# GpSimd's order in the attention units, a bank free at the addition, and late keys and values projected at the end of the mixtures

**Profile.** One profiled execution on the slowest core, in us unless ns is written; L12 is line 12 of the kernel. 1 busy time (PEld: TensorE's weight loads), 2 busy tenths in 40 slices (PEclk: granted clock), 3 DMA queues, 4 the chain that ended last, 5 costly groups with the idle time before them and its releaser, 6 DMA issues.

```text
span 2294.4 us, 39078 instructions
## 1 busy us (share of the span) xinstructions
PE 2051.6 (89%) x15561; PEld 1521.1 (66%) x15561; DVE 1252.2 (55%) x2725; ACT 738.5 (32%) x1481; POOL 507.5 (22%) x739
## 2 busy tenths in 40 slices
PE   7898799968989999986996799989999999998787
PEld 3556688834559999963553366658867776775587
DVE  5565122167784222237667988767724454554586
ACT  3441111134321111123433344222234433332553
POOL 2222200064433100026232332200000000000365
PEclk9998899969998999988998999999999999998799
DMA  2003677411005399931101111573200000000000
GB/s 97 2 2 118 253 287 278 179 48 45 16 8 211 134 327 340 329 126 47 56 2 37 74 74 74 193 300 149 92 1 1 1 1 1 1 20 1 1 18 22
DMA packets 64040, 227.38 MB, mean 99 GB/s; under 512 B 13810, under 2 KB 38898, under 8 KB 48755
## 3 DMA queue, kind: packets, MB, share of 16 engines
q1 hardware_dynamic: 59252, 212.29, 25.7%
q0 software_dynamic: 4608, 12.59, 1.7%
HBM read 183.43 MB, written 41.42 MB: 98 GB/s over the span
## 4 chain that ended last, share of the span: by engine, by line
PE 75%; DVE 11%; issue 5%; POOL 4%; ACT 3%; DMA 2%; SPq 0%; DVEq 0%; POOLq 0%; ACTq 0%
PE bank L1248 14%; PE bank L1262 7%; PE bank L880 5%; PE bank L1835 5%; PE bank L1776 5%; PE bank L457 4%; PE bank L480 4%; PE bank L417 3%; PE bank L138 3%; PE bank L938 3%; PE bank L948 3%; PE bank L873 2%; PE bank L453 2%; PE bank L2231 2%; PE bank L920 1%
## 5 line engine op out<-in xcount | busy, mean ns | idle before, releaser
L1248 PE MATMUL bank<-block_T,expert_w 128*128 128x128 f32 (+1 forms) x2352 | 279.6, 277 | 1.6 <-issue 1.6
L1248 PEld LDWEIGHTS bank<-block_T,expert_w 128*128 128x128 f32 (+1 forms) x2352 | 271.0, 189 | 14.0 <-issue 9.3
L1450 DVE TENSOR_TENSOR hidden<-silu,bank 128x256 f32<-128x256 f32 x202 | 78.5, 389 | 282.9 <-ACT silu L1338 282.7
L155 POOL TENSOR_SCALAR ln_var_eps<-ln_mean_var 128x1 f32<-128x1 f32 x128 | 31.6, 247 | 847.0 <-DVE ln_mean_var L150 846.7
L1338 ACT ACTIVATE silu<-bank 128x256 f32<-128x256 f32 x202 | 72.3, 358 | 403.0 <-PE bank L1248 403.0
L188 DVE SCALAR_TENSOR_TENSOR x_residual<-bank,gates,x_residual 128x256 f32<-128x256 f32 x80 | 38.7, 483 | 225.1 <-PE bank L491 93.3
L1534 POOL DMA_INDIRECT gathered<-sorted_y,pos_int x48 | 48.5, 1011 | 476.0 <-DMA sorted_y<-block_out 464.4
L1262 PE MATMUL bank<-expert_w,hidden 128*128 128x256 f32 (+1 forms) x588 | 141.6, 383 | 0.0
L610 DVE TENSOR_REDUCE row_max<-bank 128x4 bf16<-128x512 f32 x192 | 122.8, 681 | 17.9 <-PE bank L439 17.2
L1723 PE MATMUL bank<-phiT,x_normed_T 128*128 128x512 f32 x256 | 123.0, 625 | 0.0
L138 PE MATMUL bank<-identity,x_normed 128*128 128x128 f32 x256 | 57.1, 311 | 73.2 <-DVE x_normed L163 35.3
(11 more groups left out here) (283 smaller groups left out, 4105.2 us busy)
## 6 DMA issues: line engine op xcount, KB each, us to landing
expert_w<-in_L_experts SPq DMA_DIRECT2D x39, 1536.0 KB, 9.0
expert_w<-in_L_experts SPq DMA_DIRECT2D x23, 2176.0 KB, 8.5
combine_exp_rows<-slot_logits SPq DMA_DIRECT2D x16, 1024.0 KB, 3.8
expert_w<-in_expert_w SPq DMA_DIRECT2D x11, 1024.0 KB, 7.2
dispatch<-combine_exp_rows SPq DMA_DIRECT2D x10, 1024.0 KB, 5.4
block_rows<-sorted_x SPq DMA_DIRECT2D x62, 128.0 KB, 8.5
sorted_y<-block_out SPq DMA_DIRECT2D x62, 128.0 KB, 8.7
slot_logits<-combine_exp_rows SPq DMA_DIRECT2D x6, 1024.0 KB, 4.8
```

Of the source, the lines that this page charges most:

```text
L1248: mm = t.matmul(c.banks[o][0:m, at:at + P], w[:, col:col + m], x_in[:, k, :], start=k == 0, stop=k == KD - 1)
L1450: v.tensor_tensor(self.hid[s % 2][0:m, gr[0]:gr[0] + len(gr), :], self.silu[number % 2][0:m, 0:size].rearrange("p (c t) -> p c t", t=P), c ...
```

**Starting point.**

| what | value |
|---|---|
| time, median of 3 | 2296.79 us (2296.03 to 2297.73) |
| profiled execution | 2295.61 us; span 2294.4 us |
| busy: TensorE, VectorE, ScalarE, GpSimd | 2051.6, 1252.2, 738.5, 507.5 us |
| chain that ended last | TensorE 75%, VectorE 11%, issue 5%, GpSimd 4% |
| first attention, 18 to 197 us | TensorE busy 158.95, VectorE 111.13 us, granted clock 0.99 |
| second attention, 495 to 683 us | TensorE busy 162.04, VectorE 146.50 us, granted clock 0.94 |
| third attention, 1032 to 1220 us | TensorE busy 152.27, VectorE 126.66 us, granted clock 0.95 |
| end of the second mixture, 1003 to 1032 us | TensorE busy 19.45 us, granted clock 0.77 |

**Reference program.**

```python
x = x + tanh(g_xattn[n]) * xattn_n(layernorm(x), ctx, ctx, ...)     # n = 0, 1, 2: the change
x = x + tanh(g_ffn[n]) * ffn_n(layernorm(x), ...)                   # n = 0, 1: mixtures, top 1 and top 2

def xattn(query, key, value, ...):           # 16 heads of 16, 16 batches of 128 x 128
    Q, K, V = query @ Wq + bq, key @ Wk + bk, value @ Wv + bv
    scores = Q @ K.T                          # n = 1: + relative_time, and masked with -inf
    attn = softmax(scores / 4)
    return (attn @ V) @ Wo + bo

def ffn(x, ...):                              # n = 0, 1
    choose 1 or 2 of 8 experts for each token; y = (silu(x @ gate) * (x @ up)) @ down
```

**Change tried.**

- In the second and third attentions the keys of groups 2 and 3 and the values of group 2 (four pieces of each) are no longer projected inside the attention, but behind the mixture's last block. They get buffers of their own, which lie where the mixture's expert weights are, so ScalarE, VectorE and GpSimd begin there only after the last block that used those buffers. The values' third buffer gets its zeros anew each time.
- `o_projected`'s bank is free for TensorE when x has been updated (`added`), where before it was free after the variance.
- GpSimd adds the output bias of a batch one unit earlier and ahead of the tail's steps, and makes the mask bias one unit earlier, behind the tail's steps.
- The stage after the third attention gets its first row of slot weights in two halves, the second loaded after the first has been used.

```diff
-            self.ones2, self.kT, self.v2, self.kb = earlier.ones2, earlier.kT, earlier.v2, earlier.kb
+            self.ones2 = earlier.ones2
+            self.kT, self.v2, self.kb = earlier.kT[0:2], earlier.v2[0:2], earlier.kb[0:2]
...
+        self.kT = self.kT + [t("late_keys_T", [P, KD, self.tok]) for _ in range(2)]
+        self.kb = self.kb + [t("late_keys_bf16", [P, KD, self.tok], BF16) for _ in range(2)]
+        self.v2 = self.v2 + [t("late_values_of_two_heads", [P, self.group, HEADS, 32])]
+        self.late_end = c.at
...
-        self.o_projected = sig("attention_projected")
+        self.o_projected, self.added = sig("attention_projected"), sig("attention_added")
...
         if self.layer == 0:
-            self.carried, self.first = [], self.projections(0)
+            self.carried, self.late, self.first = [], [], self.projections(0)
         else:
             self.carried = [x for x in self.projections(1) + self.projections(0) if x[1] != "q"]
+            self.late = [x for x in self.projections(2) + self.projections(3) if x[1] == "k" or x[:2] == (2, "v")]
             self.first = [x for x in self.projections(0) if x[1] == "q"]
             slots = later if g else at_first
-            todo = [(slots[kind][m], (i, kind, m)) for i, kind, m in self.projections(g + 1) if (i, kind, m) not in self.carried]
+            todo = [(slots[kind][m], (i, kind, m)) for i, kind, m in self.projections(g + 1) if (i, kind, m) not in self.carried + self.late]
             for slot, x in sorted(todo):
                 self.behind[2 * self.group * g + slot].append(x)
-        order = self.carried + self.first + [x for u in range(units) for x in self.behind[u]]
+        order = self.carried + self.late + self.first + [x for u in range(units) for x in self.behind[u]]
         self.place_of = {x: i for i, x in enumerate(order)}
...
-                mm = t.matmul(c.banks[j][:, i * P:(i + 1) * P], self.qb4[g % 2][r, m, i, ts], self.kb[g % 2][r, m, ts],
+                mm = t.matmul(c.banks[j][:, i * P:(i + 1) * P], self.qb4[g % 2][r, m, i, ts], self.kb[g][r, m, ts],
...
-            mm = t.matmul(c.banks[2 + j].rearrange("p (h q) -> p h q", h=4), self.kT[g % 2][r, m, ts], self.q4[g % 2][r, m, :, ts],
+            mm = t.matmul(c.banks[2 + j].rearrange("p (h q) -> p h q", h=4), self.kT[g][r, m, ts], self.q4[g % 2][r, m, :, ts],
...
-                    w = self.ones2[:, ab, :] if part else self.v2[g % 2][:, bi, h, :]
+                    w = self.ones2[:, ab, :] if part else self.v2[g % 3][:, bi, h, :]
...
         mm.then_inc(*self.o_projected.up())
-        c.freed[i] = c.of_tile(c.ln_var, self.s + 1, b)
+        c.freed[i] = self.added.at(b + 1)
+
+    def late_pe(self):
+        for x in self.late:
+            self.pe_project(x)
 
...
         a.wait_ge(*self.projected.at(self.place_of[x] + 1))
+        if kind == "k":
+            a.activation(self.kb[g][:, m, :], bank, ACT.Identity, bias=self.bk[:, m:m + 1]).then_inc(*c.astep.up())
+            a.activation(self.kT[g][:, m, :], bank, ACT.Identity, bias=self.bk[:, m:m + 1]).then_inc(*self.k_kept.up())
+            return
         if g >= 2:
             a.wait_ge(*self.shifted.at(2 * (g - 1) * self.group))
-        if kind == "k":
-            a.activation(self.kb[g % 2][:, m, :], bank, ACT.Identity, bias=self.bk[:, m:m + 1]).then_inc(*c.astep.up())
-            a.activation(self.kT[g % 2][:, m, :], bank, ACT.Identity, bias=self.bk[:, m:m + 1]).then_inc(*self.k_kept.up())
-            return
         for i in range(4):
...
+    def late_act(self):
+        if self.late:
+            self.tail.late_may_begin(self.c.nc.scalar, self.late_end)
+        for x in self.late:
+            self.act_project(x)
...
         v.wait_ge(*self.projected.at(self.place_of[x] + 1))
-        if g >= 2:
-            v.wait_ge(*self.weighed.at(2 * (g - 1) * self.group))
-        apart = self.v2[g % 2][:, bi].rearrange("p (j a) (x d) -> p j (a x) d", a=2, d=16)[:, :, 0:4:3, :]
+        if g == 3:
+            v.wait_ge(*self.weighed.at(2 * self.group))
+        apart = self.v2[g % 3][:, bi].rearrange("p (j a) (x d) -> p j (a x) d", a=2, d=16)[:, :, 0:4:3, :]
         v.tensor_tensor(apart, bank[:, 0:D].rearrange("p (j a d) -> p j a d", a=2, d=16),
...
         v.wait_ge(*c.x_gated.at(self.layer * B + b + 1))
-        c.update(b, c.banks[i][:, 0:D], self.layer)
-        v.wait_ge(*c.vstep.now())
+        v.scalar_tensor_tensor(c.x[:, b, :], c.banks[i][:, 0:D], c.gates[:, self.layer:self.layer + 1], c.x[:, b, :],
+                               ALU.mult, ALU.add).then_inc(*self.added.up())
+        v.wait_ge(*self.added.at(b + 1))
         c.ln_stats(self.s + 1, b)
...
+    def late_dve(self):
+        if self.late:
+            self.tail.late_may_begin(self.c.nc.vector, self.late_end)
+        for x in self.late:
+            self.dve_project(x)
...
+    def pool_output_bias(self, b):
+        c, g = self.c, self.c.nc.gpsimd
+        g.wait_ge(*c.of_tile(c.xn_ready, self.s, b))
+        if b == 0:
+            g.wait_ge(*self.gbo_set.at(1))
+        g.tensor_tensor(c.x[:, b, :], c.x[:, b, :], self.gbo, ALU.add).then_inc(*c.x_gated.up())
...
+    def pool_zeros(self, m):
+        zeros = m.rearrange("p b (j a) c -> p b j (a c)", a=2)[:, :, :, 16:48]
+        self.c.nc.gpsimd.memset(zeros, 0.0).then_inc(*self.set_up.up())
+    def late_pool(self):
+        if self.late:
+            self.tail.late_may_begin(self.c.nc.gpsimd, self.late_end)
+            self.pool_zeros(self.v2[2])
-            zeros = m.rearrange("p b (j a) c -> p b j (a c)", a=2)[:, :, :, 16:48]
-            g.memset(zeros, 0.0).then_inc(*self.set_up.up())
+            self.pool_zeros(m)
...
         for u in range(units + 8):
-            if self.mask and u < units and u % 2 == 1 and u // 2 + 1 < B:
-                self.pool_pair(u // 2 + 1)
+            if u >= 3 and u % 2 == 1 and u // 2 - 1 < B:
+                self.pool_output_bias(u // 2 - 1)
             for k in self.tail_steps(u):
                 self.tail.tail_pool(k, self.group, B)
+            if self.mask and u < units and u % 2 == 0 and u // 2 + 1 < B:
+                self.pool_pair(u // 2 + 1)
             if u >= 4 and u % 2 == 0 and u // 2 - 2 < B:
-                b = u // 2 - 2
-                g.wait_ge(*c.of_tile(c.xn_ready, self.s, b))
-                if b == 0:
-                    g.wait_ge(*self.gbo_set.at(1))
-                g.tensor_tensor(c.x[:, b, :], c.x[:, b, :], self.gbo, ALU.add).then_inc(*c.x_gated.up())
-                c.ln_power(self.s + 1, b)
+                c.ln_power(self.s + 1, u // 2 - 2)
             for x in self.behind[u]:
...
             self.behind.carry_pe(0)
+        self.behind.late_pe()
 
...
+    def late_may_begin(self, engine, end):
+        buffers = -(-(end - self.behind.carry_end) // (BYTES[F32] * self.wide))
+        last = max(i for i in range(self.blocks) if i % self.nw < buffers)
+        engine.wait_ge(*self.downed.at(self.steps.index(("routed", last)) + 1))
...
-        self.phi_first = c.high("phi_first_row", [P, SLOTS])
+        self.phi_first = c.high("phi_first_row", [P, SLOTS // 2])
-        q = self.c.nc.sync
-        q.dma_start(self.phi_first, self.c.d["phiT"][0:1, 0, :].to_broadcast([P, SLOTS])).then_inc(*self.phi_loaded.up())
+        q, half = self.c.nc.sync, SLOTS // 2
+        for h in range(2):
+            if h:
+                q.wait_ge(*self.phi_less_first.at(4))
+            q.dma_start(self.phi_first, self.c.d["phiT"][0:1, 0, h * half:(h + 1) * half].to_broadcast([P, half])).then_inc(*self.phi_loaded.up())
-        if n == 0:
-            g.wait_ge(*self.phi_loaded.at(2))
+        if n in (0, 4):
+            g.wait_ge(*self.phi_loaded.at(2 + n // 4))
-            part, cs = self.phi[:, n // 4, n % 4 * 512:(n % 4 + 1) * 512], slice(n % 4 * 512, (n % 4 + 1) * 512)
+            cs = slice(n % 2 * 512, (n % 2 + 1) * 512)
+            part = self.phi[:, n % 4 // 2, n // 4 * SLOTS // 2:(n // 4 + 1) * SLOTS // 2][:, cs]
```

More of the change, by code:

```diff
@@ L336, in __init__ @@
         self.o_col = [t("attn_outT", [P, KD, P]) for _ in range(2)]
-        self.tables = 2 if earlier else 6
+        self.tables = 3 if earlier else 7
         sig = c.named
@@ L1345, in act @@
             self.behind.carry_act(0)
+        self.behind.late_act()
     def act_cols(self, i):
@@ L1502, in dve @@
             self.behind.carry_dve(0)
+        self.behind.late_dve()
     def pool(self):
@@ L1523, in pool @@
                                      c.xn[:, b, :], None).then_inc(*self.scattered.up())
+        self.behind.late_pool()
         for i in range(n - 3, n):
```

**Estimate beforehand.** The prediction took TensorE to set the time in the second and third attentions. Its terms, -28 + 2 + 5 - 3 - 12 + 2 = -34 us, gave 2263 us, with a range from 2246 to 2280 us.

**Outcome.** New time over old: 0.9777, so faster.

| kernel | time, median | to the kernel before |
|---|---|---|
| before | 2296.41 us (4 runs, 2295.35 to 2297.73) | |
| changed | 2244.90 us (4 runs, 2244.59 to 2246.66) | 0.9777 (0.9760 to 0.9794) |

What follows compares the result with a forecast made beforehand.

Steps and rivals of the forecast that it cites:

- I count 12 us of the 31.8: TensorE's waits for variance (19.9 us) and mask bias (11.9 us): GpSimd's new order and the earlier-freed bank return 12 us.
- 28 us from the moved work: Second and third attentions: four keys and four values taken out of each shorten TensorE's path by 14 us each.
- The four waits of 0.5 us for the bank: Each key projection in these attentions also costs TensorE 0.49 us until ScalarE frees the bank; four fewer in each.
- 12 us had been read: TensorE's work in the moved projections, keys at 1.98 us and values at 1.03 us: 12 us at each mixture's end.
- the way to the other side: VectorE and ScalarE already bind the attentions: 6 us instead of 28, order nothing, ends +5 us each; about 2301 us; slower 0.03.
- 2 and 5 us at the mixtures' ends: The moved work only partly fits TensorE's gaps of 10.06 and 6.82 us: first end 2 us longer, second 5 us.
- 3 us back from the clock: After the mixtures' ends, the granted clock should stay high for the first queries, with the gaps filled: 3 us gained.
- 2 us lost for the slot weights' second half: Third attention: the first row of slot weights comes in two halves, with GpSimd held for the second; 2 us lost.

**Why the prediction was right in direction and too small.**

**The main cause.** GpSimd's new order, with the bank's earlier release, made 39.5 of the 51.5 us: with nothing moved the kernel took 2257.6 us, against 2297.1 us. Two short jobs in GpSimd's list stood behind waits that were not theirs. The output bias (0.73 us) stood behind a copy of queries that waited for ScalarE and behind a later batch's layer norm, so VectorE's addition to x waited for it 25.6 us in seven times, up to 5.1 us, and TensorE up to 6.7 us for the bank. With the new order VectorE doesn't wait for it at all. The mask bias (3.5 us) stood behind the variance of a batch just finished, which held TensorE to 10.46 us for a batch wherever no projections hid it. With the output bias alone moved up the kernel took 2276.7 us (19 us off), so the mask bias's place and the bank brought the other 20 us together; from the changed kernel, the mask bias put back cost 16.5 us and the bank put back about 4 us. The output bias put back alone cost 67 us (2312.2 us), because the early mask bias, and GpSimd's wait before it could be made (46.5 us in the second attention), then stood ahead of it: VectorE waited 59.2 us for the output bias there, in thirteen times.

**The failed step: "I count 12 us of the 31.8."** The prediction read TensorE's two waits, 19.9 us for the variance and 11.9 us for the mask bias, and took only 12 us of them as coming back: VectorE was busy 146.5 of 188 us in a stretch of the second attention, and with the moved work and the waits gone that stretch would last 155 us, "too close to that". The term measured 39.5 us, and three things were wrong in it. First, VectorE did not bind there: the same stretch of the changed kernel did last 154.9 us, with VectorE busy for 142.7 us (92%) and TensorE for 143.3 us, and 24.3 us of the two waits went with the new order alone (7.5 us were left). Second, the cap was read in the second attention while the 12 us stood for all three: 12.5 us of the wait for the variance lay in the first (4.5 us) and the third (8.0 us), where VectorE was busy only 111 of 179 and 127 of 188 us. Third, a wait cost more than its length: with the order alone TensorE's busy time fell by 9.1 us for the same matmuls. In the second attention the same 1983 matmuls took 184.3 us before and 176.7 us then, at a granted clock of 0.89 and 0.94. The sum had a clock term for the mixtures' ends only.

The Trainium skill describes in "TensorE: Matmul & The Clock Gate", section "HAM oscillation — how this bites in real kernels", a kernel whose waits for DMA between bursts of matmuls let the clock fall, so that the next burst starts at the lower rate. Here the waits are for GpSimd, and the trace agrees in part: with the moved work under the old order, the scores behind the second of two waits of 2.24 us took 1.91 us, and those behind the first 1.13 us.

**28 us from the moved work.** Too large even in the best case, and its premise, that TensorE works without idle time between the projections and so gains all that is taken out, didn't hold: in the stretch of 188 us that the prediction read, TensorE was busy for 162.0 us. On top of the new order the move took 9.8 us off the second attention and 10.8 us off the third, 20.6 us. The four waits of 0.5 us for the bank did go in each (2.0 us), but others grew, so that idle time fell by 0.5 and 0.7 us only; and TensorE's busy time fell by 9.3 and 10.0 us where 12 us had been read, at a granted clock of 0.92 for 0.94 and 0.94 for 0.95. Under the old order it took 8.6 us off the third and nothing off the second (220.7 us against 220.1 us), and the whole kernel gained 2.7 us: where the order of GpSimd's list set the pace, less work for TensorE became longer waits and a lower clock (0.86). The clause that the removed work might return 6 us was put down as the way to the other side, with the wrong engines in it; for the move by itself it was the measured case. With the new order it brought 12.7 us net.

**2 and 5 us at the mixtures' ends, 3 us back from the clock.** Nearly right. From the last down projection to the first queries the first end grew by 1.6 us and the second by 6.2 us. In the second, VectorE's first addition of gathered rows came right behind the last late value, as the prediction had it. VectorE's timeline in the kernel before, and in the changed kernel:

```profile
1016.19 0.42 DVE L601 TENSOR_TENSOR values_of_two_heads<-bank,bv 128x256 f32<-128x256 f32 x1 [0.44 <-PE bank L408]
1016.53 0.99 DVE L1601 SCALAR_TENSOR_TENSOR x_residual<-gathered,token_weight,x_residual 128x256 f32<-128x256 f32 x2
```

```profile
986.09 0.42 DVE L618 TENSOR_TENSOR values_of_two_heads<-bank,bv 128x256 f32<-128x256 f32 x1 [0.44 <-PE bank L415]
986.43 1.00 DVE L1648 SCALAR_TENSOR_TENSOR x_residual<-gathered,token_weight,x_residual 128x256 f32<-128x256 f32 x2
```

Counted from the start of the last down projection (1004.89 and 967.14 us) this addition starts after 11.6 us before and after 19.3 us now. The clock gave 1.8 us back at the first end (the first queries took 3.67 instead of 6.66 us, but the first score came only 1.8 us sooner behind them) and nothing at the second, where the queries took 6.52 us.

**2 us lost for the slot weights' second half.** GpSimd did wait for it, 2.6 us, but none of TensorE's waits in the third attention names it, so it cost nothing that shows. That it cost nothing is not shown: no kernel was run in which this row alone was changed. The time behind the third attention was 1073.8 us before and between 1071.1 and 1076.5 us in the seven kernels that load it in halves.

**The range.** With the terms as measured, -39.5 (waits), -20.6 (moved work), +1.6 and +6.2 (mixtures' ends) and -1.8 (clock), the sum is -54 us; the 2.6 us to the measured 51.5 lie in the other stages and were not followed up. The range allowed for some 50 us at most, because the term for the waits had been capped by VectorE before it was priced.

**What to carry to other kernels.**

Where engines work through fixed lists, look for a short job that stands behind a wait of another chain: here moving two such jobs, with a bank freed 0.6 us sooner, brought 39.5 us, and taking work off the busiest engine behind it another 12.7 us. Move first the one that another engine waits for soonest: the other one moved ahead of it cost 67 us. Before work is moved off an engine, look at stretches that lack this work already (here the last group, 10.46 us a batch): if the engine waits there, the move will only uncover that wait. Price a wait of TensorE by its length and by what it does to the clock behind it, and let another engine's busy time cap the gain only in the stage where it was read, and near that busy time itself: VectorE, busy for 146.5 of 188 us, let that stretch shrink to 155 us.

**What was not expected of the hardware.**

The same matmuls of the second attention (1951 records) took 167.4 us at a granted clock of 0.92 and 180.9 us at 0.86, between two kernels that differ only in GpSimd's order and in the bank's release. Apart from one wait of 5.1 us that both have, the slower one has waits of at most 4.1 us for the variance and 3.1 us for the mask bias. Not each brings the clock down: behind the wait of 2.24 us at 646.07 us the scores still took 1.13 us, behind the next, 10.46 us later, 1.91 us. And in the second mixture's end the clock still fell from 2.4 to 1.2 GHz, though the gap had shrunk from 6.82 to 2.20 us; why it did so there and not behind the first end's gap of 0.65 us stays open.
